# Packed input loads, weight column sums on TensorE, and the causal softmax scaled by GpSimd before it is transposed

### What does this kernel compute?

```python
def block(x, Wq, bq, Wk, bk, Wv, bv, Wo, bo, w_gate, w_up, w_down):   # x (2, 1024, 128)
    xn = layernorm(x)
    Q, K, V = xn @ Wq + bq, xn @ Wk + bk, xn @ Wv + bv
    raw = Q @ K.T / sqrt(128)
    w_attn = softmax(where(causal, -inf, raw)) @ V
    Kc, Vc = mean of each 4 rows of K, V
    c_attn = softmax(Q @ Kc.T / sqrt(128)) @ Vc
    top_vals, top_idx = top_k(raw, 64)
    s_attn = softmax(zeros_like(raw).at[top_idx].set(top_vals)) @ V
    attn = ((w_attn + c_attn + s_attn) / 3) @ Wo + bo
    wg, wu, wd = w_gate / 127, w_up / 127, w_down / 127                # (384, 128), (384, 128), (128, 384)
    return x + attn + (silu(xn @ wg.T) * (xn @ wu.T)) @ wd.T
```

### What was edited?

- The 14 input transfers become six: each chunk of rows is laid out on the host so that a partition's 2 KB lie together, the four attention weights, the output bias and the three other biases are one array, and so are the three feed-forward weights.
- VectorE's weight step (row sums of the transposed weights, then scale and add) goes. TensorE multiplies each weight with a centring matrix `cmat` (identity minus 1/128), and ScalarE scales the result and adds the bias.
- The layer norm's Newton step takes three small VectorE instructions in place of four; its factor of -0.5 moves into ScalarE's evacuations and the second moment.
- GpSimd scales `p_causal` in place, over the tile's causal width, in place of making a 128x128 diagonal, and TensorE transposes the scaled tile onto the sparse one, in place of multiplying it with the diagonal.
- Ten warm-up products run in place of 13, and the order lists of all engines and of the stores are written anew (the same stages, apart from `w_aug`, in another order).

The diff without the order lists and the declarations:

```diff
-    WARM_UP = 13
+    WARM_UP = 10
...
-            sp.dma_start(x_in[:, 0:CT, :], x_v[0]).then_inc(x_loaded[0], 16)
-            sp.dma_start(x_in[:, CT:2 * CT, :], x_v[1]).then_inc(x_loaded[1], 16)
-            for i, w in ((1, wkT), (0, wqT), (2, wvT)):
-                sp.dma_start(w_in[:, i, :], w).then_inc(w_loaded, 16)
-            for i, b in enumerate((bq, bk, bv)):
-                sp.dma_start(b_in[:, i:i + 1], b.unsqueeze(1)).then_inc(w_loaded, 16)
-            sp.dma_start(w_in[:, 3, :], wo).then_inc(wvo_loaded, 16)
+            for c in range(CB):
+                sp.dma_start(x_in[:, c * CT:(c + 1) * CT, :], x_v[c]).then_inc(x_loaded[c], 16)
+            sp.dma_start(w_in[:, :], w_all).then_inc(w_loaded, 16)
             for c in range(CB, NC):
                 sp.dma_start(x_in[:, c * CT:(c + 1) * CT, :], x_v[c]).then_inc(x_loaded[c], 16)
-            sp.dma_start(wi_gate[:, :], w_gateT).then_inc(ffn_w_loaded, 16)
-            sp.dma_start(wi_up[:, :], w_upT).then_inc(ffn_w_loaded, 16)
-            sp.dma_start(wi_down[:, :, :], w_downT.rearrange("(n p) d -> p n d", p=P)).then_inc(ffn_w_loaded, 16)
-            sp.dma_start(bo_rows[:, :], bo.unsqueeze(0).to_broadcast([P, D])).then_inc(bo_loaded, 16)
+            sp.dma_start(wi_ffn[:, :, :], w_ffn.rearrange("p (n h) -> p n h", n=3)).then_inc(ffn_w_loaded, 16)
...
+                pool.wait_ge(ident_ready, 1)
+                g.tensor_scalar(cmat[:], ident[:], 1.0, -1.0 / D, ALU.mult, ALU.add).then_inc(ident_ready, 1)
...
                 pool.wait_ge(zinv_ready, t + 1)
-                if t >= 2:
-                    await_fill(pool, "turn", t - 2, 0)
-                    await_fill(pool, "turn", t - 2, 1)
-                g.tensor_scalar(ratio_diag[:, t % 2, :], ident[:, :], zinv[:, r, 0:1], zsum[:, r, 2:3], ALU.mult,
-                                ALU.mult).then_inc(diag_ready, 1)
+                pw = p_causal[:, t % CAR, 0:causal_width(t)]
+                g.tensor_scalar(pw, pw, zinv[:, r, 0:1], zsum[:, r, 2:3], ALU.mult,
+                                ALU.mult).then_inc(causal_scaled, 1)
...
+            def w_aug_():
+
+                acquire(pe, "w_aug")
+                pe.wait_ge(w_loaded, 16)
+                pe.wait_ge(ident_ready, 2)
+                for i in range(3):
+                    last = mm(bank("w_aug")[:, i * D:(i + 1) * D], w_in[:, i * D:(i + 1) * D], cmat[:], start=True,
+                              stop=True)
+                last.then_inc(fill_sem("w_aug"), 1)
+
             def w_fold(n):
 
                 acquire(pe, "w_fold", n)
-                pe.wait_ge(w_aug_ready, 3)
-                if n == 1:
-                    pe.wait_ge(wvo_loaded, 16)
-                lhsT, rhs = (w_aug[:, 0, :], w_aug[:, 1, :]) if n == 0 else (w_aug[:, 2, :], w_in[:, 3, :])
+                await_drain(pe, "w_aug")
+                lhsT, rhs = (w_aug[:, 0, :], w_aug[:, 1, :]) if n == 0 else (w_aug[:, 2, :], w_in[:, 3 * D:4 * D])
...
-                        pe.wait_ge(exp_causal, t + 1)
-                        pe.wait_ge(diag_ready, t + 1)
+                        pe.wait_ge(causal_scaled, t + 1)
...
                     if both:
-                        last = mm(dst, p_causal[:, t % CAR, key:key + P], ratio_diag[:, t % 2, :], start=False,
-                                  stop=True)
+                        last = mm(dst, p_causal[:, t % CAR, key:key + P], ident[:], start=False, stop=True,
+                                  is_transpose=True)
...
+            def w_aug_():
+                await_fill(act, "w_aug")
+                act.wait_ge(w_loaded, 16)
+                for i in range(3):
+                    last = a_(w_aug[:, i, :], bank("w_aug")[:, i * D:(i + 1) * D], ACT.Identity,
+                              bias=b_in[:, i:i + 1], scale=float(D))
+                last.then_inc(drain_sem("w_aug"), 1)
...
-                a_(x1T[:, c * CW:(c + 1) * CW], bank("xnT", c)[:, :], ACT.Identity, bias=ones[:, 0:1],
+                a_(x1T[:, c * CW:(c + 1) * CW], bank("xnT", c)[:, :], ACT.Identity, bias=ones[:, 0:1], scale=-0.5,
                    accum_out=ksum[:, c:c + 1]).then_inc(x1_ready, 1)
 
             def xnT_(c):
-                a_(xnT[:, c * CW:(c + 1) * CW], bank("xnT", c)[:, :], ACT.Copy).then_inc(drain_sem("xnT", c), 1)
+                a_(xnT[:, c * CW:(c + 1) * CW], bank("xnT", c)[:, :], ACT.Copy,
+                   scale=-0.5).then_inc(drain_sem("xnT", c), 1)
...
-            def w_aug_():
-
-                dve.wait_ge(w_loaded, 16 * 6)
-                chain(v.tensor_reduce(w_rest[:, 0, :], w_in[:, 0:3, :], AX_X, ALU.add))
-                chain(v.tensor_tensor(w_rest[:, 1, :], b_in[:, :], w_rest[:, 0, :], ALU.subtract))
-                for i in range(3):
-                    v.tensor_scalar(w_aug[:, i, :], w_in[:, i, :], float(D), w_rest[:, 1, i:i + 1], ALU.mult,
-                                    ALU.add).then_inc(w_aug_ready, 1)
...
-                chain(v.tensor_scalar(a, a, -0.5, 1.5, ALU.mult, ALU.add))
-                chain(v.tensor_tensor(r, r, a, ALU.mult))
+                chain(v.scalar_tensor_tensor(out=r, in0=a, scalar=-3.0, in1=r, op0=ALU.add, op1=ALU.mult))
...
-                v.tensor_scalar(mom[:, :], bank("moment", b)[:, 0:D], 1.0 / S, None,
+                v.tensor_scalar(mom[:, :], bank("moment", b)[:, 0:D], 0.25 / S, None,
...
+    laid_out = {
+        "x_dram": x.reshape(-1, 4, P, d).transpose(0, 2, 1, 3).reshape(-1, P, 4 * d),
+        "w_all_dram": np.concatenate([wq, wk, wv, wo, np.tile(bo, (P, 1)), np.stack([bq, bk, bv], axis=1)], axis=1),
+        "w_ffn_dram": np.concatenate([w_gate.T, w_up.T, w_down.T.reshape(-1, P, d).transpose(1, 0, 2).reshape(P, -1)],
+                                     axis=1),
+    }
```

More of the change, by code:

```diff
@@ L29 @@
[L29 to L33, removed]
@@ L44 @@
[L44 to L47, removed]
+warm_up w_aug@0 w_fold,0@1 xnT,0@2 u,0@3 raw,0,0 w_fold,1@4 xnT,1@0 moment,0@1 raw,0,1 raw,1,0 cq,0@3
@@ new lines @@
+raw,1,1 u,1@2 muvar,0@0 vco,0@1 raw,2,1 raw,2,0 raw_comp,0 raw,3,1 cq,1@3 raw,3,0 raw_comp,1 up,0,0@4
+muvar,1@0 raw,4,1 xnT,2@2 raw,4,0 vo,1@3 vo,0@0 raw,5,1 raw,5,0 gate,0,0@1 xnT,3@0 raw_comp,2 up,0,1@4
+check,0@3 raw_comp,3 gate,0,1@3 u,3@0 raw,6,1 up,0,2@4 turn,0,1@2 raw,6,0 turn,1,1@0 raw,7,1 turn,0,0@1
+gate,0,2@3 moment,1@0 turn,1,2@2 turn,0,2@1 raw,7,0 attend,1@2 raw_comp,4 turn,1,0@0 up,1,0@4 attend,0@1
+check,1@0 attend_part,1,0 raw,8,0 attend_part,0,0 raw_comp,5 attend_part,0,1 attend_part,1,1 cq,3@0 raw,8,1
@@ new lines @@
+down,0@3 raw_comp,6 turn,3,1@0 muvar,3@3 vo,2@2 turn,3,2@1 turn,2,0@4 raw,9,0 turn,2,1@3 gate,1,0@4
+raw_comp,7 turn,2,2@1 u,2@3 vo,3@2 turn,3,0@1 up,1,1@0 raw,9,1 gate,1,1@2 attend,3@3 attend,2@0
+attend_part,2,0 attend_part,2,1 raw,10,0 up,1,2@1 gate,1,2@4 up,3,0@2 check,2@1 vco,1@2 raw,10,1
+attend_part,3,0 gate,3,0@1 raw_comp,8 attend_part,3,1 raw,11,0 up,3,1@0 gate,3,1@2 raw,11,1 raw,12,0
+raw_comp,9 turn,4,0@4 raw,12,1 turn,4,2@1 raw_comp,10 cq,2@3 turn,4,1@4 raw,13,0 turn,5,1@1 raw,13,1
@@ new lines @@
+turn,5,0@3 raw_comp,11 raw,14,0 raw,14,1 muvar,2@2 down,1@1 turn,5,2@4 attend,4@2 up,3,2@0 attend_part,4,0
+raw_comp,12 gate,3,2@3 attend_part,4,1 attend,5@4 turn,6,2@1 raw,15,1 up,2,0@2 turn,6,0@0 turn,6,1@3
+attend_part,5,0 attend_part,5,1 turn,7,2@0 raw_comp,13 gate,2,0@2 turn,7,1@1 turn,7,0@0 raw,15,0 check,3@4
+up,2,1@3 attend,7@1 raw_comp,14 attend,6@4 down,3@0 attend_part,6,0 attend_part,6,1 gate,2,1@3 raw_comp,15
+turn,8,1@0 attend_part,7,0 attend_part,7,1 turn,8,2@4 turn,8,0@2 turn,9,0@0 turn,9,1@1 turn,9,2@4 up,2,2@2
@@ new lines @@
+attend,8@0 attend_part,8,0 attend,9@4 attend_part,8,1 turn,10,1@2 turn,10,2@1 gate,2,2@3 attend_part,9,0
+check,4@1 attend_part,9,1 attend,10@2 turn,10,0@1 turn,11,0@4 attend_part,10,0 turn,11,2@0 attend_part,10,1
+turn,11,1@1 attend,11@4 turn,12,1@0 turn,12,0@3 attend_part,11,0 attend_part,11,1 turn,13,1@2 turn,12,2@1
+down,2@3 turn,13,2@0 turn,13,0@2 check,5@1 attend,13@4 attend,12@0 attend_part,12,0 attend_part,13,0
+attend_part,13,1 attend_part,12,1 turn,14,1@1 turn,14,2@2 turn,14,0@3 turn,15,1@4 attend,14@0 turn,15,0@2
@@ L48 @@
+turn,15,2@1 attend_part,14,0 attend,15@3 attend_part,15,0 attend_part,15,1 attend_part,14,1
 """
 VECTOR_ORDER = """
[L50 to L68, removed]
+consts ln_stats,0 ln_apply,0 ln_stats,1 consts2 ln_apply,1 ln_stats,2 evac,0,0 kbar,0 moment,0 evac,0,1
@@ new lines @@
+evac,1,0 norms,0 cq,0 evac,1,1 muvar,0 ln_stats,3 guess,0 evac,2,1 norms,1 evac,2,0 evac_comp,0 evac,3,1
+cq,1 norms,2 ln_apply,2 evac,3,0 muvar,1 evac,4,1 evac_comp,1 evac,4,0 guess,1 sides,0 ln_apply,3 flip,0
+aims,0 flip,1 near,0 near,1 closest,0 closest,1 evac,5,1 evac,5,0 pick,0 sides,1 evac_comp,2 verdict,0
+flip,2 sparse,0 flip,3 near,2 aims,1 sums,0 evac_comp,3 sums,1 evac,6,1 hidden,0,0 hidden,0,1 norms,3
+evac,6,0 closest,2 near,3 moment,1 closest,3 evac_comp,4 pick,1 evac,7,0 verdict,1 sparse,1 hidden,0,2
@@ new lines @@
```

(101 more changed lines are left out.)

43 lines of the change are left out of this document (2 added, 41 removed).

### Where does the old version spend its time?

The page is one execution under the profiler, slowest core; times in us unless marked ns, Lnnn a source line. Parts: engine busy times, 40 slices in busy tenths (PEclk is TensorE's granted clock), DMA queues, the critical chain, the costliest instruction groups (busy, mean ns, idle before and its releaser), DMA issues.

```text
span 178.3 us, 3707 instructions
## 1 busy us (share of the span) xinstructions
PE 163.0 (91%) x1042; PEld 124.7 (70%) x1042; DVE 148.2 (83%) x536; ACT 138.8 (78%) x289; POOL 80.6 (45%) x131
## 2 busy tenths in 40 slices
PE   6589999992689999999999999999999999999994
PEld 6455544440655878676666777678888899999994
DVE  2678999999997999999899889999698977797201
ACT  2043179999499999897899999899999894937550
POOL 2248368476328627184309884471024731740400
PEclk9988999999699999999999999999999999999999
DMA  5640000000000000000000000000000000000001
GB/s 156 161 125 2 0 4 0 0 4 0 2 0 2 0 6 15 15 4 0 16 4 15 6 0 0 18 0 2 20 2 15 15 17 17 1 19 15 17 15 33
DMA packets 6281, 3.30 MB, mean 18 GB/s; under 512 B 880, under 2 KB 6256, under 8 KB 6256
## 3 DMA queue, kind: packets, MB, share of 16 engines
q1 hardware_dynamic: 6256, 3.02, 6.0%
HBM read 1.97 MB, written 1.05 MB: 17 GB/s over the span
## 4 chain that ended last, share of the span: by engine, by line
PE 56%; DVE 23%; issue 8%; ACT 8%; SPq 2%; DMA 1%; DVEq 0%; ACTq 0%
PE work L680 15%; PE score L579 10%; PE work L507 7%; PE work L661 7%; PE work L627 6%; DVE near L988 4%; PE work L612 4%; DVE m L994 4%; PE comp_bank L587 3%; DVE scores L911 3%; ACT p_sparse L748 2%; DVE xn L852 2%; DVE p_sparse L1032 2%; PE work L595 1%; ACT pT L769 1%
## 5 line engine op out<-in xcount | busy, mean ns | idle before, releaser
L740 ACT ACTIVATE sg_skip<-scores,nthr 128x1024 bf16<-128x1024 f32 x32 | 36.6, 1144 | 1.1 <-DVE nthr L896 0.8
L579 PE MATMUL score<-x1T,uT 128*128 128x512 f32 x64 | 33.7, 616 | 1.2 <-ACT x1T L704 0.4
L680 PEld LDWEIGHTS work<-vo,pT 128*128 128x128 f32 x256 | 31.0, 192 | 2.7 <-issue 2.4
L769 ACT ACTIVATE pT<-work 128x512 f32<-128x512 f32 (+1 forms) x48 | 24.6, 521 | 10.5 <-PE work L507 9.0
L680 PE MATMUL work<-vo,pT 128*128 128x128 f32 x256 | 32.3, 275 | 0.0
L507 PE MATMUL work<-ident,p_sparse 128*128 128x128 f32 x128 | 28.8, 273 | 0.6 <-ACT p_sparse L748 0.6
L661 PE MATMUL work<-ratio_diag,p_causal 128*128 128x128 f32 x144 | 25.1, 275 | 0.0
L455 POOL TENSOR_SCALAR ratio_diag<-ident,zinv,zsum 128x128 f32<-128x128 f32 x16 | 8.2, 516 | 35.0 <-DVE zinv L1061 28.9
L440 POOL TENSOR_SCALAR nthr<-signs,nslope,nthr_off 128x1 f32<-128x1 f32 x32 | 15.1, 474 | 19.8 <-ACT sg_skip L740 19.5
L911 DVE TENSOR_SCALAR_CACHE_REDUCE scores<-score 128x512 f32<-128x512 f32 (+3 forms) x44 | 22.5, 534 | 1.3 <-PE score L579 0.9
L661 PEld LDWEIGHTS work<-ratio_diag,p_causal 128*128 128x128 f32 x144 | 21.8, 191 | 1.4 <-issue 1.4
(11 more groups left out here) (128 smaller groups left out, 322.8 us busy)
## 6 DMA issues: line engine op xcount, KB each, us to landing
x_in<-L_attn_x_dram SPq DMA_DIRECT2D x4, 256.0 KB, 3.5
out_dram<-x_in SPq DMA_DIRECT2D x16, 64.0 KB, 1.5
wi_gate<-L_ffn_w_gate_dram SPq DMA_DIRECT2D x1, 192.0 KB, 3.9
wi_up<-L_ffn_w_up_dram SPq DMA_DIRECT2D x1, 192.0 KB, 4.0
...
```

What stands on the lines that cost most here:

```text
L579: mm(score_bank[h][:, :], query(t), x1T[:, first:first + HALF], start=True, stop=True).then_inc(half_filled[h], 1)
L680: last = mm(bank("attend", t)[:, 0:D], pT[:, t % 2, k * P:(k + 1) * P], v, start=(k == TB), stop=(k == TB - 1))
L740: a_(dst, scores[:, t % XR, 0:S], ACT.Sign, bias=nthr[:, r, row_tile(t):row_tile(t) + 1], scale=1.0, accum_out=signs[:, r, row_tile(t):row ...
L769: a_(pT[:, t % 2, n * CT * P:n * CT * P + w], bank("turn", t, n)[:, 0:w], ACT.Copy).then_inc(drain_sem("turn", t, n), 1)
```

### What were the times without the change?

| what | value |
| --- | --- |
| measured, median of three | 181.63 us |
| the profiled execution: its own time, its span | 180.55 us, 178.3 us |
| TensorE busy | 163.0 us (91%), 1042 matmuls |
| VectorE busy | 148.2 us (83%) |
| ScalarE busy | 138.8 us (78%) |
| GpSimd busy | 80.6 us (45%) |
| products of `p_causal` with the diagonal | 144, mean 275 ns each |
| transposes of `p_sparse` tiles of the same size | 128, mean 273 ns each |

### Faster or slower?

Change in run time: -3.7%.

The kernel after takes 175.26 us (median of four runs, 172.84 to 178.62) where the kernel before took 181.10 us beside it. The ratio is 0.9633, with a 95% interval of 0.9524 to 0.9741: 3.7% faster. The runs of after scatter more than those of before. Three of them go with the mean clock that TensorE was granted: 172.84 us at 0.980, 175.25 and 175.28 us at 0.961. The fourth, 178.62 us at 0.981, does not; the interval leaves it out as disturbed, and what lengthened it is not shown. The profiled execution took 175.28 us, with a span of 173.5 us. The input transfers are six now; before they were 15, and not the 14 given above.

A forecast was written before the change was run, and what follows sets the result against it. The prediction took VectorE to bound the start, with VectorE and later TensorE nearly always busy afterwards. Its sum was 2.2 - 0.3 = 1.9 us gained, giving 179.6 us, in a range of 177.4 to 181.9 us.

The forecast's parts named there:

- The transposes of the causal tiles cost TensorE what the products did, so they bring nothing.: Causal tiles on TensorE: transposing costs the same as multiplying, 273 against 275 ns in the table, so no gain.
- The first transposes should come 1.6 us earlier, the second chunk 1.8 to 2.5 us.: Kernel start: without VectorE's weight step and one layer norm link, transposes come 1.6 us earlier, second chunk 1.8 to 2.5.
- the 1.41 us of hold-up: Kernel start: the first chunk's reciprocal root, ready at 6.29 us, waits for VectorE's weight step until 7.70.
- the saved link: Layer norm on VectorE: one link of about 0.2 us (8.08 to 8.28) goes from each layer norm.
- the forecast 2.2: Gain term of the sum, 2.2 us, before 0.3 us is taken off for GpSimd's wider scalings.
- A head start is handed on and not absorbed.: After the start: busy VectorE (20 to 60 us) and TensorE (100 to 140 us) keep the same work, so the lead survives.
- 0.3 us for GpSimd's wider scalings.: Between row sums and transposes: scaling the causal width on GpSimd adds latency per tile; 0.3 us allowed as a loss.
- the 870 forecast: GpSimd's scaling of one tile: 0.87 us at the mean causal width of 576, against 0.52 for the diagonal.
- The new orders taken as neutral.: Order lists: the rewritten orders were given no gain or loss in the sum.
- The strongest way to the other side: Tiles 4 to 11: wide scalings delay transposes, the new order fills gaps worse; head start and 1 us more lost, 182.6 us.

### Why was the prediction right or wrong?

The prediction gave 179.6 us, in a range of 177.4 to 181.9 us; 175.26 us was measured. The direction was right, the size was not. The main cause of the gain is that TensorE transposes the 72 causal tiles with one matmul each, where the float32 product with the diagonal took two: with two matmuls again and all else as in the kernel after, the time rose by 5.9 us at a like clock (178.71 against 172.84 us, one run of each). A slip of the sum: 1.9 us off 181.63 is 179.7 and not 179.6 us; nothing hangs on it.

- **"The transposes of the causal tiles cost TensorE what the products did, so they bring nothing."** This is the step that failed. It compared the mean of one matmul (273 and 275 ns) and not how many matmuls a tile needs. The page of before has 144 of them for 72 causal tiles, and 128 for 128 sparse ones. After has 72. TensorE's queue moves on by 0.11 us for each, so the change takes 7.9 us off an engine that was busy for all of 100 to 140 us. With everything of the change kept but the causal tiles multiplied by the identity (144 matmuls), the kernel took 178.71 us in its one run at a mean clock of 0.981, against 172.84 us of after at 0.980; three more runs, at 0.953, took 182.60 to 182.90 us, against 175.25 and 175.28 us of after at 0.961. So the transposes are worth 5.9 us there, and up to 7.5 us with the difference in clock. They win it where TensorE is the limit: with the products the third group of tiles was masked 2.0 us later than in after, the last group 7.3 us later. In the old orders and with the old start, transposing in place of multiplying was worth 2.3 us by the medians (182.08 against 179.74 us) and 2.9 us by the ratios. The Trainium skill, "TensorE: Matmul & The Clock Gate", section Terms, says that TensorE's transpose mode is four times faster for FP32. The traces here show a factor of two in the number of matmuls for a tile of 128x128, and a pace of 0.11 us for each kind.
- **"The first transposes should come 1.6 us earlier, the second chunk 1.8 to 2.5 us."** VectorE did come 1.65 us earlier (first normalised rows at 6.83 in place of 8.48 us), as the 1.41 us of hold-up and the saved link said. The transposes came 0.3 us earlier and the second chunk not at all (16.06 against 16.03 us). The weights did not keep up: they landed by 5.15 us, but centring products, a table load of 1.28 us on ScalarE that began only when the weights had landed, and three scalings brought the weight product to 8.36 us, in TensorE's list ahead of the transposes. Then TensorE ran between 15 and 18 us at a granted clock of 0.59, where before it was 0.97, and the second chunk's four transposes took 1.06 in place of 0.60 us. The loads, the weight step and the shorter Newton step put alone into the kernel before made it 2.7 us faster by the ratio, and 0.9 to 1.7 us at a like clock. That this is near the forecast 2.2 is luck, as it does not come by this way; only 0.2 us of it is traced, outside the span.
- **"A head start is handed on and not absorbed."** No head start was left at 16 us. The first group of tiles was still masked 2.3 us earlier (45.25 against 47.52 us), and with the whole change in the orders of before only 0.75 us earlier (46.77 us), so most of that lead comes with the new order of the stages. The third group was masked at 88.69 against 88.88 us: that lead was absorbed in the middle. The gain in the span arose after it: the last group was masked 1.6 us earlier (160.29 against 161.91 us), and 3.2 us more came from there to the end (13.2 against 16.4 us). The shorter tail is the work of the new orders and not of the transposes: with the whole change in the old orders it was 16.1 us, and with the new orders and the products 13.5 us.
- **"0.3 us for GpSimd's wider scalings."** The mechanism was right, the term somewhat small. One scaling took 957 ns in the mean, against the 870 forecast, and with the scaling alone in the kernel before the time rose by 0.5% (0.2 to 0.8), 0.9 us; at a like clock it rose by 0.5 us.
- **"The new orders taken as neutral."** They were worth about 0.9% or 1.7 us, with intervals that overlap: with the whole change in the orders of before the kernel took 176.87 us, ratio 0.9727 against 0.9633. At a like clock they were worth about 4.1 us (172.84 us against 176.68 to 177.07 us), from one run of after. The difference is in the clock: the four runs in the old orders had mean clocks of 0.980 to 0.989, those of after 0.961 in two of four; whether the new orders lower it is not shown. They pay little without the transposes: with the products they gave 178.71 us at 0.981 and 182.60 to 182.90 us at 0.953, while the orders of before, with the new start and the diagonal, gave 178.95 us at 0.981 and 179.88 us at 0.971.
- **The strongest way to the other side**, wide scalings that delay the transposes of the middle tiles, did not come about: the time fell, and TensorE, busy for 39.09 of the 40 us from 100 to 140 us, was no longer without spare time there.

By parts, from the ratios and in the orders of before: the start brings 2.7 us; the transposes bring 2.9 us and GpSimd's scaling costs 0.9 us of it, which leaves 2.0; start, scaling and transposes together bring 4.9 us. The new orders bring 1.7 us more, as far as the overlapping intervals tell. At a mean clock of 0.980 to 0.981 the steps are 180.2 us before, 178.95 with the start, 176.9 with the scaling and the transposes too, and 172.84 with the new orders, where the second and the last figure are one run each. The parts are not independent: without the transposes the new orders bring next to nothing at a like clock, and with the old orders the transposes bring half as much.
